# Four of the first chunk's sixteen coefficient blocks weighed on VectorE instead of GpSimd

**Profiler page.** The page is one execution under the profiler, slowest core; times in us unless marked ns, Lnnn a source line. Parts: engine busy times, 40 slices in busy tenths (PEclk is TensorE's granted clock), DMA queues, the critical chain, the costliest instruction groups (busy, mean ns, idle before and its releaser), DMA issues.

```text
span 1146.5 us, 27990 instructions
## 1 busy us (share of the span) xinstructions
PE 1027.0 (90%) x10088; PEld 722.1 (63%) x10088; DVE 909.1 (79%) x4747; ACT 395.0 (34%) x741; POOL 646.9 (56%) x798
## 2 busy tenths in 40 slices
PE   5899979877868685689999999999999999999998
PEld 3434444323313223577888888888888888888887
DVE  3776557989999999699999899998989999834110
ACT  2266645543444452222222222222222222222211
POOL 6330510433021325997887868878688787867511
PEclk9799989987989788679999999999999999999999
DMA  7534225131221103510000000000100010010000
GB/s 207 142 131 142 92 83 155 58 104 40 84 69 44 51 7 109 214 73 6 23 21 21 23 21 17 27 11 27 32 11 23 22 32 12 26 32 2 1 19 10
DMA packets 60346, 63.81 MB, mean 56 GB/s; under 512 B 7184, under 2 KB 56592, under 8 KB 59696
## 3 DMA queue, kind: packets, MB, share of 16 engines
q1 hardware_dynamic: 59728, 61.63, 16.9%
q10 hardware_dynamic: 480, 0.39, 0.2%
HBM read 42.34 MB, written 19.66 MB: 54 GB/s over the span
## 4 chain that ended last, share of the span: by engine, by line
PE 71%; DVE 16%; issue 4%; POOL 3%; ACT 2%; DMA 2%; SPq 1%; ACTq 0%; DVEq 0%; POOLq 0%
PE bank L1393 68%; DVE mem L1303 4%; PE bank L1396 3%; DVE mem L1352 1%; SPq L507 1%; DMA parts_d<-mem 1%; DVE mem L1180 1%; DVE mem L1179 1%; ACT mem L989 1%; DVE mem L1239 1%; DVE mem L1184 1%; DVE mem L1176 1%; DVE mem L1188 0%; POOL mem L786 0%; POOL mem L794 0%
## 5 line engine op out<-in xcount | busy, mean ns | idle before, releaser
L1393 PE MATMUL bank<-mem 128*128 128x32 bf16 (+6 forms) x9608 | 978.5, 274 | 81.3 <-DVE mem L1303 32.6
L1393 PEld LDWEIGHTS bank<-mem 128*128 128x128 bf16 (+4 forms) x9608 | 669.4, 122 | 345.7 <-issue 153.9
L862 POOL TENSOR_TENSOR mem<-mem 128x1536 bf16<-128x1536 bf16 x128 | 352.9, 2763 | 101.6 <-DVE mem L1347 55.0
L1303 DVE TENSOR_REDUCE mem<-bank 128x1 f32<-128x512 f32 x256 | 167.8, 683 | 58.7 <-PE bank L1393 57.8
L989 ACT ACTIVATE mem<-bank 128x512 f32<-128x512 f32 x256 | 148.0, 602 | 180.7 <-PE bank L1393 179.6
L1352 DVE TENSOR_TENSOR mem<-mem,bank 128x2048 bf16<-128x2048 bf16 x128 | 155.0, 1213 | 68.0 <-PE bank L1393 67.8
L1044 ACT COPY mem<-bank 128x512 f32<-128x512 f32 x128 | 75.0, 586 | 110.6 <-PE bank L1393 110.6
L869 POOL TENSOR_TENSOR mem<-mem 128x512 f32<-128x512 f32 x64 | 81.6, 1274 | 50.9 <-ACT mem L1033 50.9
L1396 PE MATMUL bank<-mem 128*128 128x128 f32 (+3 forms) x480 | 75.1, 288 | 34.9 <-DVE mem L1097 11.4
L1396 PEld LDWEIGHTS bank<-mem 128*128 128x128 f32 (+3 forms) x480 | 55.4, 141 | 75.1 <-issue 44.1
L723 POOL TENSOR_TENSOR mem<-mem 128x32 f32<-128x32 f32 (+5 forms) x224 | 45.8, 243 | 96.5 <-DVE mem L1188 96.5
(11 more groups left out here) (109 smaller groups left out, 744.0 us busy)
## 6 DMA issues: line engine op xcount, KB each, us to landing
mem<-parts_d SPq DMA_DIRECT2D x186, 64.0 KB, 2.3
parts_d<-mem SPq DMA_DIRECT2D x16, 384.0 KB, 3.0
mem<-in_L_ffn_expert_down SPq DMA_DIRECT2D x16, 256.0 KB, 2.8
downT_d<-mem SPq DMA_DIRECT2D x16, 256.0 KB, 3.1
mem<-downT_d SPq DMA_DIRECT2D x4, 1024.0 KB, 7.7
mem<-in_L_ffn_expert_up SPq DMA_DIRECT2D x4, 1024.0 KB, 11.3
tok_d<-mem SPq DMA_DIRECT2D x16, 160.0 KB, 1.8
mem<-tok_d SPq DMA_DIRECT2D x16, 160.0 KB, 2.4
```

What stands on the lines that cost most here:

```text
L862: nc.gpsimd.tensor_tensor(ow[q % 2], i0, i1, ALU.mult).then_inc(ow_rdy, 1)
L1303: nc.vector.tensor_reduce(nmx[g % 2][:, i % TB, i // TB:i // TB + 1], psum[n % 3][:, :], AX.X, ALU.max, negate=True).then_inc(s_max, 1)
L1393: return nc.tensor.matmul(o, l, r, start=first, stop=last)
```

**Starting point.**

| | before |
|---|---|
| median of 3 runs | 1147.44 us (1147.17 to 1150.76) |
| profiled execution, its own time | 1148.26 us |
| its span | 1146.5 us |
| TensorE busy | 1027.0 us (90%) |
| VectorE busy | 909.1 us (79%) |
| ScalarE busy | 395.0 us (34%) |
| GpSimd busy | 646.9 us (56%) |
| GpSimd's weighing (L862), 128 blocks | 352.9 us, 2763 ns each |
| VectorE's comparison `oh` (L1352), 128 blocks | 155.0 us, 1213 ns each |
| granted TensorE clock, 440 to 480 us | 0.77 |
| granted TensorE clock, 480 to 500 us | 0.52 |
| granted TensorE clock, 500 to 510 us | 1.00 |

**Computes.**

```python
x = x + xattn(layernorm(x), ctx, ctx)
# expert layer, on layernorm(x), for each token t and head h
sim = einsum('bthpd,hkpd->pbthk', q, keys)            # two lists of 64
s1, i1 = top_k(sim[0], 16); s2, i2 = top_k(sim[1], 16)
final_scores, pk = top_k(s1[..., :, None] + s2[..., None, :], 16)   # of 256 sums
final_idx = (i1 * 64 + i2) at pk
hidden = gelu(einsum('btd,bthkd->bthk', x_norm, expert_down[final_idx]))
out = einsum('bthk,bthkd->btd', hidden * relu(final_scores), expert_up[final_idx])
```

**Patch.** VectorE weighs blocks 0 to 3 of the first chunk, each right behind its comparison, and counts them on a semaphore of its own. GpSimd weighs blocks 4 to 15 of the first chunk and all blocks of the later chunks. Whoever waits for a weighed block waits on the semaphore that belongs to it.

```diff
+        ow_own = sem("ow_own")
...
+        OWN = 4
+
         def block_weighed(eng, c):
 
-            at_least(eng, ow_rdy, c + 1)
+            if 0 <= c < OWN:
+                eng.wait_ge(ow_own, c + 1)
+            elif c >= OWN:
+                eng.wait_ge(ow_rdy, c + 1 - OWN)
...
# GpSimd
             def run(*where):
                 for q, k, par, kk, now in walk(*where):
-                    if on(kk, -1, 6):
+                    if on(kk, -1, 6) and (k + 1) * 16 + q >= OWN:
                         weigh((k + 1) * 16 + q, par, q)
...
# VectorE, one_hots, behind the comparison into oh[q % 2]
+                if c < OWN:
+                    dve.wait_ge(oj_rdy, c // OJB + 1)
+                    i0, i1 = weighing(q, tt)
+                    nc.vector.tensor_tensor(ow[q % 2], i0, i1, ALU.mult).then_inc(ow_own, 1)
```

**Outcome.** The kernel needs nearly the same time, 0.4% less.

| | before | after |
|---|---|---|
| median of 20 runs | 1149.2 us (1146.4 to 1155.37) | 1145.26 us (1141.15 to 1149.96) |
| ratio, after to before | | 0.996, 95% interval 0.9948 to 0.9972 |
| profiled execution, its own time | 1148.26 us | 1143.52 us |
| its span | 1146.5 us | 1141.7 us |
| GpSimd's weighing | 128 blocks, 352.9 us | 124 blocks, 341.6 us |

The kernel became faster by 0.28% to 0.52%, which is 3.2 to 6.0 us of 1149.2, with the ratio itself at 4.6 us. (Ratios here compare the kernel with the one before over all their runs, so they differ a little from the quotient of the two medians.) The new median lies within the forecast range. VectorE took over four weighings (3.9 us) and yet shows 4.4 us fewer busy: its last two pairs of normalisations no longer stand held up, which takes 6.7 us off; the other 1.6 us of the difference is not explained here.

A forecast was written before the change was run, and what follows sets the result against it. GpSimd was taken to set the pace of the first chunk's stage; weighing block 4 4.2 us earlier gave 1147.4 - 4.2 = 1143.2 us. The prediction was stated as 1143.3 us, range 1141.0 to 1146.8.

The forecast's parts named there:

- GpSimd sets the pace of the first chunk's stage: First chunk's stage: GpSimd's eight weighings from 464.66 us stand back to back, 2.73 us each, while comparisons wait for TensorE.
- The sum: the later of two arrivals: Block 4 weighed near 460.4 us instead of 464.66, after GpSimd's weight parts (about 459.7) and VectorE's comparison (near 460.3).
- VectorE's part: First chunk's stage: VectorE wins back 6.6 us from two held-up pairs of normalisations and pays 3.6 us for four weighings.
- The size, 4.2 us: Block 4 of the first chunk is weighed 4.2 us earlier, and the whole stage moves forward by that.
- The base, 1147.4 us: Whole kernel before the change: the time from which the prediction subtracted 4.2 us.
- The gain reaches the end: Later stretches: TensorE and VectorE are full, with no slack to swallow or add to the 4.2 us.
- The smaller gain at half the rate: VectorE's four weighings at half the comparison's rate: 1.6 us each takes 2.8 us back, gain some 1.4 us.
- The way to the other side: VectorE's weighings take 2.76 us each, four 11.0 us; kernel ends at 1150.5 us; slower by over 0.3%: chance 0.08.

**Why the prediction was right, and in what it was not.**

The main cause of the outcome: two of GpSimd's weighings, those of blocks 2 and 3, stood in an unbroken row of its work (the second scale of the attention's last tiles, two weighings, the weight parts, then the weighing of block 4), and the first chunk's stage moves with block 4, the first that GpSimd weighs behind them. Between the stage's start, the first comparison of four blocks, and the weighing of block 4 lie 24.46 us before and 19.67 us after. The difference of 4.79 us adds up from the rows: two weighings gone, 5.48 us from start to start; the second scale done 0.16 us earlier; less 0.49 us in which GpSimd now waits for VectorE, and 0.36 us by which one cast got longer (0.65 us for 0.29). With only blocks 2 and 3 moved the gain at block 4 was 4.06 us and the time ratio 0.9966 (0.9946 to 0.9985); with only blocks 0 and 1 moved it was 0.18 us and 0.9999 (0.9981 to 1.0018). With GpSimd weighing everything and only VectorE freed it was 0.93 us.

- **GpSimd sets the pace of the first chunk's stage.** Held. The eight weighings from block 4 on stand back to back and take 21.79 us after as they took 21.80 before, and they start 4.7 us earlier by the clock of the trace.
- **The sum: the later of two arrivals.** The prediction let block 4 begin when both GpSimd's weight parts (near 459.7 us) and VectorE's next comparison (near 460.3 us) are done. Held: they were done at 459.49 and 459.90 us, and VectorE came last, as forecast. No working was given for the 459.7; the second scale's end and the weight parts' length of before give 459.1 (456.4 and 2.7 us), and the longer cast makes up most of the rest.
- **VectorE's part.** Most of the working went into VectorE: 6.6 us won back from two pairs of normalisations that GpSimd held up, less 3.6 us for four weighings. The pairs fell from 3.15 and 5.15 us to 0.74 and 0.89, so 6.7 us, and the weighings took 0.95, 0.95, 0.95 and 1.06 us, so 3.9. Left open was how much that regained time is worth by itself, and it is little. With the hold-up taken away alone, by letting the normalisations read from PSUM while GpSimd weighed everything, VectorE was 5.0 us earlier at its next comparison and block 4 only 0.93 us earlier. VectorE's regained time made room for the gain. Had VectorE begun that comparison near 462 us as before, block 4 could not have been weighed before about 463.2 us, and the gain would have been below 2 us; that is argued from the rows and was not run.
- **Which of the four blocks carry the gain.** The prediction did not say. Blocks 0 and 1 free no time on GpSimd's path: behind each of their weighings it had waited for VectorE's statistics anyway, 1.18 us and 2.17 us. Moved alone they gave 0.18 us at block 4; on top of blocks 2 and 3 they gave another 0.73 us, since they end the first hold-up of VectorE.
- **The size, 4.2 us.** Mis-sized by 0.6 us, mainly in the term of VectorE's net gain. Its comparison was forecast 3.0 us earlier (459.0 us for 462.01) and came 3.4 us earlier, reckoned from the stage's start: the four weighings put the work behind them off by 3.3 us only, as one of them filled a wait of 0.37 us for GpSimd. The rest is rounding and 0.1 us from that comparison to block 4. Measured: 4.79 us at block 4, 4.8 us less span, and 0.28% to 0.52% in the times.
- **The base, 1147.4 us.** This was the median of three runs. Twenty runs give 1149.2 us, so the time of 1143.3 us was forecast 2.0 us too low (1145.26 measured), and 1.8 us of that is the base. It says nothing on the mechanism; the range of 1141.0 to 1146.8 us took it in.
- **The gain reaches the end.** Held: from VectorE's first product of a hidden block to the last addition it is 639.24 us before and 639.20 after. The reason given, that TensorE and VectorE are both full, holds for TensorE (589.94 of the 600 us from 500 on, before the change) and not for VectorE (505.78 us).
- **The smaller gain at half the rate.** The prediction put a weighing at half the comparison's rate at 1.6 us, and the gain then at 1.4 us. From the comparison's 1213 ns for 2048 elements half the rate gives 1.8 us for 1536, and 0.6 us of gain. The weighing took 0.95 us, so it did not come to that.
- **The way to the other side.** It needed VectorE's weighing to take 2.76 us, as GpSimd's. It took 0.95 us for 1536 elements with both operands in SBUF, which is near the comparison's rate (1212 ns for 2048). The Trainium skill, page "VectorE: DVE Perf Modes", section "The perf-mode tier table", puts a bf16 tensor_tensor from SBUF at twice the base rate, 1224 ns for 2048 elements. The trace agrees: 0.62 ns an element here, 0.60 by that figure.

The hold-up has a shape worth seeing. VectorE's normalisation with its tensor input in SBUF, or with two operands there, ended only when a GpSimd weighing ended: pairs took 3.15 and 5.15 us, and 3.35 and 5.42 us in the form with two operands. The same normalisation with its input in PSUM took 0.99 us a pair beside the same weighing. The Trainium skill, page "SBUF — State Buffer", section "Who interferes with whom", says that VectorE and GpSimd share a pair of SBUF ports that one instruction holds alone for its whole length, when VectorE's instruction runs in a mode that uses both ports or has two SBUF inputs while GpSimd's reads SBUF. The runs agree in all three forms as far as the times go; which mode the normalisation ran in no trace shows.

**What to carry to other kernels.**

Before moving work off an engine, find on its timeline which pieces of it stand back to back up to the event that others wait for, and count those first: here two moved weighings gave 4.1 us, and the other two 0.2 us alone and 0.7 us on top of them. When two engines arrive at a point nearly together, ask of each what it wins: with VectorE alone relieved by 5.0 us, block 4 was weighed 0.9 us earlier, as GpSimd was still busy. Where a change is worth a third of a per cent, measure it in the trace from a mark just ahead of it to a mark just behind it; the span alone misleads, since the kernel that left all weighing on GpSimd and read its normalisations from PSUM had a span of 1143.4 us against 1146.5 before, and 2.1 of those 3.1 us came from a stage that began earlier (438.13 us instead of 440.20).

**What the runs showed of the hardware that was not expected.**

- The hold-up works in both directions. While VectorE weighed (449.77 to 450.72 us), a GpSimd product of 2 elements per partition, 0.20 us at its other run in this stage, took 0.79 us; while VectorE weighed block 3 (456.89 to 457.95 us), a GpSimd cast took 0.65 us instead of 0.29. Not every overlap costs as much: a GpSimd instruction of 128 elements that began 0.03 us ahead of that weighing kept its length (0.53 us, 0.54 before), and the weighing took 1.06 us instead of 0.95. Timeline of after:

```profile
449.98 0.79 POOL L802 TENSOR_TENSOR mem<-mem 128x2 f32<-128x2 f32 x1
...
456.22 0.20 POOL L802 TENSOR_TENSOR mem<-mem 128x2 f32<-128x2 f32 x1
...
456.86 0.53 POOL L752 TENSOR_SCALAR mem<-mem 128x128 f32<-128x128 f32 x1
...
457.46 0.65 POOL L754 CAST mem<-mem 128x128 bf16<-128x128 f32 x1
```

- One normalisation of 256 float32 elements took 0.41 us from SBUF when undisturbed, and 0.53 to 0.54 us from PSUM beside GpSimd's weighing. From SBUF, one beside the weighing took up to 2.85 us.
- The chunks' work, 639.2 us, repeated within 0.04 us in six traces, while the start of the first chunk's stage scattered over 4.2 us. In these six traces what scatters from run to run lies ahead of that stage.
